# A four-layer graph network: a counter of its own for the features' load, and the counts' diagonal placed from another DMA queue

### Which function is being tuned?

```python
edge_index = jnp.stack([src, dst])
x = _layernorm(x + _L0_gnn_ref(x, edge_attr_64, ..., edge_index), axis=-1)
x = _layernorm(x + _L1_gnn_ref(x, edge_index, ...), axis=-1)
x = _layernorm(x + _L2_gnn_ref(x, edge_index, edge_weight, ...), axis=-1)
x = _layernorm(x + _L3_gnn_ref(x, edge_index, edge_type_16, edge_weight, ...), axis=-1)

def _L1_gnn_ref(x, edge_index, Wp, bp, W0, b0, W1, b1, W2, b2):
...
    h = jax.nn.gelu(x @ Wp + bp, approximate=False)
    loops = jnp.arange(n)
    src = jnp.concatenate([edge_index[0], loops])
    dst = jnp.concatenate([edge_index[1], loops])
...
    for W, b in ((W0, b0), (W1, b1), (W2, b2)):
        msg = (h @ W)[src] * norm[:, None]
        h = jax.ops.segment_sum(msg, dst, num_segments=n) + b
    return h
```

### What does the change do?

The features' load increments a new counter, `features_landed`, instead of the one that it shared with the edges' lists. The waits on the shared counter in the first block go from 80 to 64 (four loads of 16 instead of five), and `pre0`, the layer norm of layer 0, waits for the new counter. The two DMAs of the diagonal, with their wait for the zeroed counts, move from SP's program, after its 26 iterations, to ScalarE's program, ahead of its iteration 26 (`nz + nw` is 10 + 16).

```diff
+        s_feat = sem("features_landed")
...
                 sp.wait_ge(s_x1.h, 1)
-                sp.dma_start(X[0:PU, :, :], I["x"].rearrange("(p b) d -> p b d", b=NB)).then_inc(s_ld.h, 16)
-                sp.wait_ge(s_ld.h, 80)
+                sp.dma_start(X[0:PU, :, :], I["x"].rearrange("(p b) d -> p b d", b=NB)).then_inc(s_feat.h, 16)
+                sp.wait_ge(s_ld.h, 64)
...
-                dve.wait_ge(s_ld.h, 80)
+                dve.wait_ge(s_ld.h, 64)
...
-            s_ld.past(80)
+            s_ld.past(64)
...
                         for a, b in ((0, nz), (nz, nz + nw), (nz + nw, nz + nw + 1), (nz + nw + 1, steps)):
+                            if a == nz + nw:
+                                act.wait_ge(s_z0.h, s_z0.at(16 * A_TILES))
+                                for half in range(2):
+                                    own = bass.AP(cnt_t.tensor, half * (HB * (P * PITCH) + NB * P * PITCH),
+                                                  [[PITCH, PU], [P * PITCH + PU, HB], [1, PU]])
+                                    act.dma_start(own, bc_mid(ident[0:PU, 0:PU], HB)).then_inc(s_self.h, 16)
                             with act.Fori(a, b) as i:
...
-                        sp.wait_ge(s_z0.h, s_z0.at(16 * A_TILES))
-                        for half in range(2):
-                            own = bass.AP(cnt_t.tensor, half * (HB * (P * PITCH) + NB * P * PITCH),
-                                          [[PITCH, PU], [P * PITCH + PU, HB], [1, PU]])
-                            sp.dma_start(own, bc_mid(ident[0:PU, 0:PU], HB)).then_inc(s_self.h, 16)
                         for n in range(whole * BODY, steps * BODY):
...
         def pre0(dve, link):
+            dve.wait_ge(s_feat.h, s_feat.at(16))
             link(dve.tensor_copy(V[:, :, :], X[:, :, :]))
```

### What did one profiled run look like?

One profiled execution on the slowest core, in us unless ns is written; L12 is line 12 of the kernel. 1 busy time (PEld: TensorE's weight loads), 2 busy tenths in 40 slices (PEclk: granted clock), 3 DMA queues, 4 the chain that ended last, 5 costly groups with the idle time before them and its releaser, 6 DMA issues. The chain is left out here.

```text
span 8814.3 us, 124153 instructions
## 1 busy us (share of the span) xinstructions
PE 6226.0 (71%) x28192; PEld 4179.5 (47%) x28192; DVE 4663.0 (53%) x12653; ACT 1363.4 (15%) x3846; POOL 5539.4 (63%) x4341
## 2 busy tenths in 40 slices
PE   3888995437778704777861399999995998555552
PEld 1777885226666603444541255555552554333331
DVE  8998897656666698788756100000002006544446
ACT  0122221024444401111122100000000003100000
POOL 0677776577777778877778756656663000577772
PEclk6555555568888855555555699999997999655555
DMA  7788884548888813444421399999995884211111
GB/s 322 258 300 299 301 297 133 157 78 233 232 229 229 231 7 50 73 73 74 68 31 1 60 306 298 298 300 300 300 299 162 305 292 172 101 52 52 52 52 34
DMA packets 1226607, 1567.45 MB, mean 178 GB/s; under 512 B 582767, under 2 KB 1067305, under 8 KB 1196555
## 3 DMA queue, kind: packets, MB, share of 16 engines
q1 hardware_dynamic: 862872, 1099.16, 38.3%
q0 software_dynamic: 338688, 205.34, 14.6%
q10 hardware_dynamic: 24816, 260.52, 7.5%
HBM read 1084.58 MB, written 479.99 MB: 178 GB/s over the span
## 5 line engine op out<-in xcount | busy, mean ns | idle before, releaser
L353 POOL DMA_INDIRECT cnt_t<-tot,idx x832 | 1539.4, 1850 | 469.9 <-issue 228.2
L353 POOL DMA_INDIRECT wgt_t<-wsum,idx x832 | 1378.2, 1657 | 698.7 <-DMA wgt_t<-wsum,idx 422.6
L349 POOL DMA_INDIRECT G<-rel_t,gi x880 | 834.0, 948 | 1113.5 <-ACT gi L1217 845.1
L353 POOL DMA_INDIRECT rec_s<-slot,pos_i x896 | 930.6, 1039 | 482.4 <-issue 432.5
L2197 PE MATMUL pS<-At,Z 128*128 128x448 f32 x2800 | 1068.7, 539 | 98.4 <-DMA At<-cnt_t 98.4
L349 POOL DMA_INDIRECT Z<-kv_t,gdst_i x880 | 843.8, 959 | 292.5 <-issue 251.3
L1239 PE MATMUL pw<-oh,G 128*128 128x128 f32 x1760 | 564.6, 468 | 548.7 <-DVE oh L1255 402.7
L2197 PEld LDWEIGHTS pS<-At,Z 128*128 128x128 f32 x2800 | 524.0, 189 | 596.2 <-issue 493.6
L1950 PE MATMUL pw<-late,Y 128*128 128x128 f32 x1760 | 694.9, 498 | 91.7 <-ACT late L1923 70.4
L1239 PEld LDWEIGHTS pw<-oh,G 128*128 128x128 f32 x1760 | 415.8, 319 | 697.4 <-issue 452.3
L2229 DVE SCALAR_TENSOR_TENSOR early<-pT,dinv,rowb 125x128 f32<-125x128 f32 x100 | 35.1, 351 | 1239.1 <-PE pT L2184 1239.1
(11 more groups left out here) (478 smaller groups left out, 10119.9 us busy)
## 6 DMA issues: line engine op xcount, KB each, us to landing
At<-cnt_t SPq DMA_DIRECT2D x300, 1568.0 KB, 8.6
wgt_t<-zt ACTq DMA_DIRECT2D x100, 1568.0 KB
At<-wgt_t SPq DMA_DIRECT2D x100, 1568.0 KB, 7.8
cnt_t<-zt ACTq DMA_DIRECT2D x60, 1568.0 KB
cnt_t<-zt SPq DMA_DIRECT2D x40, 1568.0 KB
Z<-q_t SPq DMA_DIRECT2D x880, 66.0 KB
u_d<-V SPq DMA_DIRECT2D x220, 256.0 KB
Y<-u_d SPq DMA_DIRECT2D x220, 256.0 KB
```

The lines of the kernel that those rows point to most:

```text
L349: nc.gpsimd.indirect_dma_start(dst, None, table, bass.IndirectOffsetOnAxis(ap=idx.bitcast(U32), axis=0),).then_inc(s.h, 16)
L353: nc.gpsimd.indirect_dma_start(table, bass.IndirectOffsetOnAxis(ap=idx.bitcast(U32), axis=0), src, None,  **({"compute_op": ALU.add} if ad ...
```

### What were the times without the change?

| | |
|---|---|
| median of 3 runs | 8819.68 us (8807.05 to 8833.49) |
| profiled execution | 8816.07 us, span 8814.3 us |
| PE busy | 6226.0 us (71%) |
| GpSimd (POOL) busy | 5539.4 us (63%) |
| VectorE (DVE) busy | 4663.0 us (53%) |
| ScalarE (ACT) busy | 1363.4 us (15%) |
| sort loop ends | about 1499 us |

### What did the forecast say?

It took the kernel to wait for one transfer in two places, the features at the start and the diagonal at the sort loop's end: 24 + 6 = 30 us, 8819.7 - 30 = about 8789 us, range 8756 to 8808.

### What happened to the run time?

About level: a run takes 0.4% less time than it did.

| | before | after |
|---|---|---|
| median of 7 runs each | 8828.78 us (8807.05 to 8833.49) | 8782.99 us (8778.31 to 8800.11) |
| profiled execution, span | 8814.3 us | 8786.0 us |
| sort's records: first and last scatter | 263.4 and 1497.9 us | 239.7 and 1465.7 us |

The ratio is 0.996, with a 95% interval of 0.9951 to 0.997: 26 to 43 us less. The medians differ by 45.8 us, the means of the seven runs by 37.7 us. The busy times are those of before within 10 us on every engine; what went is in the main idle time.

A forecast was written before the change was run, and what follows sets the result against it.

The forecast's parts named there:

- The start: Kernel start: with the features on their own counter, VectorE stops waiting for them; up to 26 us earlier, 24 us gained.
- The reading that the four small loads were through by 10 us: Kernel start: four smaller loads, issued from 2.51 us, are done by 10 us; VectorE can go on at about 11.1 us.
- The 2 us allowed for the sort's loads behind the features: Start of the sort: its own loads queue behind the features, moving until about 35 us; 2 us of the gain lost.
- The diagonal: End of the sort's loop: the hold passes to ScalarE, which does one step between two holds; about 6 us gained, not 40.
- the forecast was 1409: End of the sort's loop: ScalarE, held by the weights' next zeroing, is free at about 1409; its next copy came at 1414.89 before.
- The other side: Slower outcome, chance 0.04: the loop's end loses 30 us, the start gains only 15; about 8835 us.
- The slower case: ScalarE held longer than SP was, behind zeroing in its queue, and the sort's loads wait for features; about 8835 us, chance 0.04.
- The case without a hold: End of the sort's loop: ScalarE's queue takes the diagonal without holding the engine, the stall vanishes; about 8758 us.

### Why was the prediction right?

The main cause is the earlier start. The features' wait at the head of the kernel held VectorE 25.98 us; without it the sort's first scatter comes 23.7 us earlier, and with the counter alone, the diagonal left on SP's queue, the sort ended 24.0 us earlier; the kernel took 43.2 us less than before in one comparison of medians and 24.4 us less in another. The rest is the diagonal: moved alone, it ended the sort 8.4 us earlier. Both together ended it 32.2 us earlier.

- **The start: 24 us were forecast, 23.7 measured.** The reading that the four small loads were through by 10 us was right: VectorE went on at 11.01 us, where 11.1 was forecast. The 2 us allowed for the sort's loads behind the features measured 2.85 us.
- **The diagonal: 6 us were forecast, 8.4 measured.** The prediction said that the hold of an issuing engine would move from SP to ScalarE, not vanish; it gave no reason why an issue holds its engine. With the diagonal moved alone, ScalarE was held 18.36 and 20.80 us, where SP had been held 22.52 and 18.77 us. ScalarE got one step done between its two holds, and the step after it came at 1406.61 us instead of 1414.89; the forecast was 1409. This part is read at the sort's end alone: by the times, the counter alone with 8780.74 us took no longer than the whole change with 8782.99 us.
- **Why the engine is held at all.** An issue was held where a large DMA ahead of it on the same queue, 3125 pieces of 500 B, was still being moved. The other queue was not held: while ScalarE stood, SP issued in 0.37 us. Behind less, the hold was small or came later: with the diagonal in 50 DMAs, three or four behind each step, an issue took 0.39 us in the median, half of the about 0.8 us that such a DMA takes to move (an estimate: the hold of 39.6 us by 50), and the sort ended another 21.2 us earlier. Behind the features' load, still moving, two small loads of the changed kernel were issued in 0.40 and 0.39 us and the third was held 6.07 us. How much may wait on a queue before the hold begins was not measured. With the diagonal's rows split into 112 and 13 instead of 125, the hold fell from 39.6 to 15.5 us. So it is neither the engine's cost per piece of 500 B nor the bytes, but the time of the transfer, which 125 rows make long. That shows in the DMA queues' table of the changed kernel, from 1343 to 1382 us, the time of the hold (q10 is ScalarE's queue; columns: packets, MB, share of the time of 16 engines):

```profile
q10 hardware_dynamic: 5650, 2.82, 31.2%
```

A share of 31.2% is that of 5 engines of 16 (31.25%). The Trainium skill ("DMA: Bandwidth & Descriptors", section "Why a DMA increments its semaphore by 16 and not by 1") says that a DMA is spread over the largest number of engines up to 16 that divides the slowest dimension of both its source and its destination, which gives 5 for 125 rows and 16 for 112. The traces agree, with 31.2% for the 125 rows and 95.6% in the shorter hold of the 112 and 13.

- **The other side did not come.** The slower case asked for a longer hold of ScalarE behind the zeroing in its queue. Its two holds summed to 39.6 us, SP's to 41.3. The case without a hold, at 8758 us, did not come either; it took the 50 pieces to get there, at 8751.91 us.
- **To the end.** 30 us were forecast. The gain of 32.2 us at the sort's end is 28.3 us between the spans of the two traces, and 26 to 43 us between the runs, whose medians differ by 45.8. That the time came within 7 us of the forecast (8819.7 - 30 is 8789.7, given as 8789) is in part luck, for the stages behind the sort scatter by more: from the sort's last scatter to the end of the span, two executions of the kernel with the counter alone took 7307.8 and 7327.9 us, the kernel before 7316.4, the changed one 7320.3. So what lies beyond 32 us is not shown to come from the change. A kernel with the new counter that still waited for the features, whose sort ended no earlier, measured 0.9987 (0.9978 to 0.9996) of the time before; whether those few us are chance or a shift of the later stages was not settled. The prediction gave 0.64 to faster: the ratio's interval lies wholly below 1, though a gain of 0.3 to 0.5% would count as the same by a bar of 2%.

### What carries over to other kernels?

Give a load a counter of its own when its reader comes much later than the other loads of its group: what a shared wait costs is the landing of its slowest member, here 26 us of waiting. Moving a slow DMA to another engine's queue moves the hold with it; cut the DMA into small pieces and spread their issues over the steps, or give it a number of rows that spreads over all DMA engines. With runs that scatter by 20 us, judge a change of 10 to 30 us by the moment in the trace at which the changed stage ends, beside the time.

### What did the runs show of the hardware?

The Trainium skill ("DMA: Bandwidth & Descriptors", section "Issuing engines are not separate DMA queues") calls the sequencer's time to start a DMA usually small beside the DMA itself. That holds here for the weights' zero tiles, which ScalarE issued in 0.34 us each before the change, and not behind the diagonal: the second of its two issues held SP 22.16 us, and a single zero tile behind it held ScalarE 20.79 us. The features' load, too, goes to 125 rows, and its share is again that of 5 engines of 16: the DMA share was 0.31 from 26 to 36 us before the change, at 133 GB/s, where the zero tiles reached 424 GB/s from 60 to 65 us. Whether 112 and 13 rows would shorten that load was not tried.
